# Graph attention on one core: the first pair of row halves as two blocks of one half, and shifts spread without diagonals

### What is the reference?

```python
h = relu(layernorm(x))
Wh, We = h @ W, entity @ W
scores = (Wh @ a1)[:, None] + (We @ a2)[None, :]
e = where(adj > 0, leaky_relu(scores, 0.2), -9e15)
x = x + elu(softmax(e, axis=1) @ entity + h)
h = relu(layernorm(x))
x = x + (adj == 1) @ h + h
```

### Which lines change?

The first pair becomes two blocks of one half each. A step of such a block still fills 1024 columns, but with two entity tiles of 512 rows each: 16 steps per block, so the number of steps stays 128, and VectorE and ScalarE issue two instructions per step there. The first block needs 8 chunks instead of 16. Its sums come out in four parts (two halves of the lanes, two blocks), which TensorE adds with the matrices `both` and `four`. The order of the preparation changes as well: the score limits ahead of the centring, the entities' sums after the first class sums, the third and fourth normed pairs after the reading. For every block, the shift is spread by matmuls with a repeated column as weights and the identity as moving data, instead of by a product of ones with diagonals that VectorE built.

```diff
-HALVES = (2, 2, 2, 2)
+HALVES = (1, 1, 2, 2, 2)
-PIECE_AT = (47, 51, 57, 61, 67, 71, 79, ...
+PIECE_AT = (49, 53, 59, 63, 69, 73, 79, ...
...
 # shifts
-                for i in range(0, s, SUB):
-                    v.tensor_tensor(vd[:, i:i + SUB], eyeb[:].unsqueeze(1).to_broadcast([P, SUB, P]),
-                                    vb[:, 2, i:i + SUB].unsqueeze(2).to_broadcast([P, SUB, P]),
-                                    ALU.mult).then_inc(vd_ready, 1)
 # v_rows
-                t.matmul(bank_s(b, i), onesb[:], vd[:, i * SUB:(i + 1) * SUB].rearrange("p c k -> p (c k)"),
-                         start=True, stop=True).then_inc(vrow_ps, 1)
+                for c in range(SUB):
+                    k = i * SUB + c
+                    mm = t.matmul(bank_s(i)[:, c * P:(c + 1) * P], vb[:, 2, k:k + 1].to_broadcast([P, P]), eyeb[:],
+                                  start=True, stop=True)
+                mm.then_inc(vrow_ps, 1)
...
 # a step on VectorE (ScalarE likewise)
+                m = 2 // HALVES[b]
+                for r in range(m):
+                    at = tile_at(b, jt * m + r)
+                    e = jt % 2 * 2 * HALF + r * HALF
+                    y = v.scalar_tensor_tensor(out=yp[:, n % YS, r * HALF:r * HALF + W], in0=s8b[:, pair(b) % 2, cols(b)],
+                                               scalar=t8neg[:, at:at + 1], in1=am[:, (chunk0[b] + c) % RING, e:e + W],
+                                               op0=ALU.max, op1=ALU.add)
...
 # sums_out on ScalarE
+                if single(b):
+                    if b == 0:
+                        act.wait_ge(esp_ready, 1)
+                    sc.copy((tm, rs)[b][:], dens).then_inc(den_sb, 2)
+                    sc.copy((ta, num)[b][:], acc2(b)).then_inc(num_sb, 2)
+                    return
...
+            def combined():   # TensorE
+                ...
+                for s in range(2):
+                    t.matmul(pb[s * D:(s + 1) * D, 3], both, (ta, num)[s][:], start=True, stop=True,
+                             tile_position=(0, s * D))
+                for s in range(2):
+                    at = D + 32 * s
+                    mm = t.matmul(turned[at:at + 32], four, (tm, rs)[s][:], start=True, stop=True, tile_position=(0, at))
+                mm.then_inc(comb_ps, 1)
...
 # TensorE ahead of the loop
-            for p in range(NP):
-                t.matmul(pb[:, p], centre, xs[:, p], start=True, stop=True).then_inc(x0_ps, 1)
-            variance(0)
             pe.wait_ge(wrow_sb, 1)
             pe.wait_ge(w1_sb, 1)
             pe.wait_ge(m2_ready, 1)
             t.transpose(turned[0:2, 2 * P:3 * P], m2[:, 0:2], eyef).then_inc(m2t_ps, 1)
             ...
-            for p in range(1, NP):
-                variance(p)
+            pe.wait_ge(ld_x, 16)
+            centred_first(0)
+            centred_first(1)
+            variance(0)
+            centred_first(2)
+            variance(1)
+            centred_first(3)
+            variance(2)
+            variance(3)
             deviation(0)
-            deviation(1)
             pe.wait_ge(gtab_ready, 1)
+            for k in range(2):
+                biggest(0, k)
+            s_rows(0)
+            s_cols(0)
+            biggest(0, 2)
             pe.wait_ge(ld_ent, 16)
+            pe.wait_ge(s8_ready, 2)
             ... # the entities' sums, 16 matmuls
-            biggest(0, 0)
+            deviation(1)
+            for k in range(3, NQ):
+                biggest(0, k)
             deviation(2)
-            biggest(0, 1)
+            turn(0, 0)
+            v_rows(0, 0)
             deviation(3)
             ...
```

More of the change, by code:

```diff
@@ L75, in graph_layers, with block_at, single, pair @@
     NC = chunk0[NB]
-    STEPS_ALL = NB * NT
+    NC_STEPS = [NT * m // 2 for m in HALVES]
+    start_of = [sum(NC_STEPS[:b]) for b in range(NB + 1)]
+    STEPS_ALL = start_of[NB]
     def width(b):
         return HALVES[b] * HALF
+    def block_at(n):
+        b = max(b for b in range(NB) if start_of[b] <= n)
+        return b, n - start_of[b]
+    def single(b):
+        return HALVES[b] == 1
+    def pair(b):
+        return first[b] // 2
+    def cols(b):
+        return slice(first[b] % 2 * HALF, first[b] % 2 * HALF + width(b))
     def tile_at(b, jt):
@@ L335, in unit_of, with natural @@
         def unit_of(j):
[L336 to L347, removed]
+            return j // 2 + 1
+        def natural(p):
+            at = slice(p * 2 * SUB, (p + 1) * 2 * SUB)
+            return rs.rearrange("p (t d) -> p t d", d=D), at
         OWN = [v for v, (p, j) in enumerate(ORDER) if j // 2 == p]
@@ L434, in _ @@
                     load(q)
-            for q in range(16, RING):
+            for q in range(16, 18):
                 load(q)
@@ L456, in _ @@
             g.tensor_tensor(esp[:, 1], esp[:, 1], esum[:, 1], ALU.add).then_inc(esp_ready, 1)
+            for q in range(18, RING):
+                load(q)
             def deviations(b):
@@ L485, in _ @@
                     u += 1
-                if b >= 1 and jt == FIN[b - 1]["vs"] + 1:
-                    deviations(b - 1)
+                if b >= 2 and jt == FIN[b - 2]["vs"] + 1:
+                    deviations(b - 2)
                 for w in OWN:
@@ L492, in _ @@
                 own(w)
-            deviations(NB - 1)
+            deviations(NP - 1)
             for w in OWN[6:]:
@@ L505, in _, with s_rows @@
             sc.copy(eyeb[:], eyef).then_inc(eyeb_ready, 1)
[L507 to L512, removed]
+            def s_rows(p):
+                if p >= 2:
+                    act.wait_ge(y_made, start_of[p])
+                for i in range(2):
+                    act.wait_ge(srow_ps, 2 * p + i + 1)
+                    sc.copy(s8b[:, p % 2, i * HALF:(i + 1) * HALF], bank_s(i)).then_inc(s8_ready, 1)
             def v_rows(b, h):
@@ L516, in v_rows @@
                 act.wait_ge(vrow_ps, h + 1)
-                if b >= 2 and i == 0:
+                if b >= 3 and i == 0:
                     act.wait_ge(am_ready, chunk0[b - 1])
                     act.wait_ge(lone_ready, b - 1)
-                sc.copy(vx[:, b % 2, i * HALF:(i + 1) * HALF], bank_s(b, i)).then_inc(vx_ready, 1)
+                at = h % 2 * HALF
+                sc.copy(vx[:, pair(b) % 2, at:at + HALF], bank_s(i)).then_inc(vx_ready, 1)
             def sums_out(b):
[L523 to L527, removed]
+                act.wait_ge(pv_done, start_of[b + 1])
+                if single(b):
[4 more added lines that the diff above has]
+                    return
+                p = pair(b)
+                act.wait_ge(inv_ps, p)
+                act.wait_ge(a_ready, p)
+                act.wait_ge(h_ready, p)
                 sc.copy(inv, dens[D:P, :]).then_inc(den_sb, 1)
@@ L530, in sums_out @@
                 sc.copy(num[:], acc2(b)).then_inc(num_sb, 2)
+            def combined():
+                act.wait_ge(comb_ps, 1)
+                sc.copy(inv, turned[D:P]).then_inc(inv_in, 1)
+                sc.copy(num[:], pb[:, 3]).then_inc(comb_sb, 1)
             def negatives(b):
@@ L577, in s_cols @@
                 sc.copy(s8c[:, at].rearrange("p (u s c) -> p u c s", s=2, c=SUB),
-                        pb[:, 3, at].rearrange("p (u c s) -> p u c s", c=SUB, s=2)).then_inc(s_col, 1)
+                        bank_c(pairs.start)[:, at].rearrange("p (u c s) -> p u c s", c=SUB, s=2)).then_inc(s_col, 1)
+            s_rows(0)
+            s_cols(range(0, 1))
             act.wait_ge(esum_ps, 1)
             sc.copy(ta[:, 0:4 * (D + 1)], turned[:, 0:4 * (D + 1)]).then_inc(esum_sb, 1)
-            s_rows(0, 0)
@@ L594, in _ @@
+                for r in range(m):
+                    y = yp[:, n % YS, r * HALF:r * HALF + width(b)]
+                    at = tile_at(b, jt * m + r)
+                    e = sc.activation(y, y, ACT.Exp, bias=tbias[:, at:at + 1])
+                e.then_inc(exp_done, 1)
                 if n == COLS_AT[-1] + 1:
                     s_cols(range(1, NP))
[L596 to L599, removed]
+                if b >= 1 and jt == 1:
+                    sums_out(b - 1)
@@ L613, in _ @@
                 if b + 1 < NB:
-                    for i, h in enumerate(range(first[b + 1], first[b + 2])):
-                        if jt == SROWS[b][i] + 1:
-                            s_rows(b + 1, h)
+                    if b >= 1 and jt == SROWS[b] + 1:
+                        s_rows(b)
+                    for h in range(first[b + 1], first[b + 2]):
                         if jt == VROWS[b] + 1:
@@ L619, in _ @@
             sums_out(NB - 1)
[L620 to L624, removed]
+            negatives(NP - 1)
+            squares(NP - 1)
+            variances(NP - 1)
+            highs(NP - 1)
+            middles(NP - 1)
         @block.vector
@@ L684, in read_sums @@
                 W = width(b)
-                sums = pa[:, 0:HALVES[b]].rearrange("p k i -> p (k i)").bitcast(I32)
+                k = first[b] % 2
```

(107 more changed lines are left out.)

234 lines of the change are left out of this document (117 added, 117 removed).

### What did one profiled run look like?

How to read it: one execution, slowest core, us unless ns; L and a number is a source line. 1 busy time by engine, 2 the same in 40 slices (tenths; PEclk the granted TensorE clock), 3 DMA queues, 4 the chain that set the end, 5 groups by cost and what they waited for, 6 DMA issues and landing times.

```text
span 406.3 us, 5556 instructions
## 1 busy us (share of the span) xinstructions
PE 350.4 (86%) x2291; PEld 124.7 (31%) x2295; DVE 304.3 (75%) x303; ACT 183.1 (45%) x206; POOL 112.2 (28%) x165
## 2 busy tenths in 40 slices
PE   0568535999887779999898999997989999999996
PEld 0244211323121113233232332332323333334564
DVE  3282069968999998988999879699997899833211
ACT  1130114645646566744476556535556456532100
POOL 4189901101102114134311131202013199000500
PEclk9977955999999999999999999999999999999999
DMA  7999999875858987775598967999999990000011
GB/s 221 238 213 212 214 213 213 138 128 106 154 105 116 169 129 123 123 137 92 97 146 133 149 104 120 99 100 96 108 89 107 107 98 2 2 2 0 2 53 52
DMA packets 15848, 47.85 MB, mean 118 GB/s; under 512 B 1552, under 2 KB 1616, under 8 KB 15568
## 3 DMA queue, kind: packets, MB, share of 16 engines
q0 software_dynamic: 14656, 44.05, 71.1%
q1 hardware_dynamic: 1168, 3.46, 2.3%
HBM read 111.46 MB, written 1.05 MB: 277 GB/s over the span
## 4 chain that ended last, share of the span: by engine, by line
PE 51%; DVE 27%; issue 6%; POOL 6%; another core or an unknown queue 3%; ACT 3%; DMA 3%; SPq 1%; DVEq 0%; ACTq 0%
PE pb L1077 17%; DVE yp L819 15%; PE pb L1005 9%; PE pb L1092 8%; PE pa L1005 8%; DVE am L735 7%; DMA xs<-xt 3%; ACT yp L593 2%; POOL yp L425 2%; POOL rstd L424 2%; PE pa L926 2%; PE pa L906 2%; PE pb L1016 1%; PE pa L970 1%
## 5 line engine op out<-in xcount | busy, mean ns | idle before, releaser
L593 ACT ACTIVATE yp<-yp,tbias 128x1024 f32<-128x1024 f32 x128 | 146.3, 1149 | 112.6 <-DVE yp L819 110.6
L819 DVE SCALAR_TENSOR_TENSOR yp<-s8b,t8neg,am 128x1024 f32<-128x1024 f32 x128 | 160.9, 1295 | 15.3 <-PE pb L1092 14.7
L1077 PE MATMUL pb<-yp,enta 128*64 128x512 f32 x512 | 136.1, 617 | 24.3 <-ACT yp L593 23.4
L387 POOL DMA_DIRECT2D am<-adj_t x64 | 35.2, 557 | 151.7 <-DVE yp L819 151.3
L735 DVE TENSOR_TENSOR am<-am,vx 128x4096 uint16<-128x4096 uint16 x32 | 73.6, 2299 | 2.2 <-ACT vx L520 1.4
L1092 PE MATMUL pb<-yp,onesf 128*32 128x512 f32 x512 | 68.3, 605 | 0.1
L1077 PEld LDWEIGHTS pb<-yp,enta 128*64 128x64 f32 x512 | 29.1, 136 | 93.8 <-ACT yp L593 68.2
L1005 PE MATMUL pb<-am,h 128*64 128x512 bf16 (+1 forms) x432 | 55.1, 379 | 0.0
L1005 PEld LDWEIGHTS pb<-am,h 128*64 128x64 bf16 x432 | 26.3, 110 | 39.5 <-issue 28.7
L396 POOL DMA_DIRECT2D am<-adj_t x16 | 11.5, 717 | 61.6 <-DVE yp L819 61.6
L1005 PE MATMUL pa<-am,h 128*64 128x512 fp8e4 x240 | 28.2, 380 | 0.0
(11 more groups left out here) (145 smaller groups left out, 259.4 us busy)
## 6 DMA issues: line engine op xcount, KB each, us to landing
am<-adj_t POOLq DMA_DIRECT2D x80, 512.0 KB, 7.7
edge<-adj_t POOLq DMA_DIRECT2D x4, 512.0 KB, 10.3
enta<-ent SPq DMA_DIRECT2D x1, 1040.0 KB, 5.2
xs<-xt SPq DMA_DIRECT2D x1, 1024.0 KB, 11.1
out<-yp SPq DMA_DIRECT2D x4, 256.0 KB, 2.0
mats<-eye SPq DMA_DIRECT2D x1, 256.0 KB, 6.7
wt_sb<-w_t SPq DMA_DIRECT2D x1, 32.0 KB, 2.2
a_sb<-a_cols SPq DMA_DIRECT2D x1, 0.5 KB, 2.1
```

Of the source, the lines that this page charges most:

```text
L387: pool.dma_start(am[:, q % RING], adj_t[q]).then_inc(landed[q % RING], 16)
L593: sc.activation(y, y, ACT.Exp, bias=tbias[:, at:at + 1]).then_inc(exp_done, 1)
L819: v.scalar_tensor_tensor(out=yp[:, n % YS, 0:W], in0=s8b[:, b % 2, 0:W], scalar=t8neg[:, at:at + 1], in1=am[:, (chunk0[b] + c) % RING, jt ...
L1077: t.matmul(acc2(b)[s * D:(s + 1) * D, :], enta[:, tile_at(b, jt), 0:D], yp[:, n % YS, s * HALF:(s + 1) * HALF], start=(jt == 0), stop=(jt ...
```

### What were the times without the change?

| | before |
|---|---|
| median of 3 runs | 409.32 us (408.3 to 410.26) |
| profiled execution, own time | 408.06 us |
| its span | 406.3 us |
| TensorE matmul busy | 350.4 us (86%) |
| VectorE busy | 304.3 us (75%) |
| ScalarE busy | 183.1 us (45%) |
| GpSimd busy | 112.2 us (28%) |
| DMA moved, 20 to 50 us | 213 to 214 GB/s |
| TensorE clock granted, 50 to 60 us | 0.50 of full speed |
| TensorE clock granted, from 75 us | 1.00 |

### What was expected?

The prediction took VectorE as the limit in the first pair's loop and TensorE as busy 49.67 of 50 us afterwards. Its terms, -10 + 2.4 + 1 - 1.5 = -8.1 us, gave 401.2 us, range 397 to 407.

### Did it help?

Run time went down by 2.4%.

| | before | after |
|---|---|---|
| median | 408.81 us (407.92 to 410.26, 4 runs) | 399.47 us (397.26 to 403.67, 4 runs) |
| ratio to before | | 0.9757, interval 0.9724 to 0.9791 |
| profiled execution, its span | 408.06, 406.3 us | 403.67, 401.9 us |
| TensorE matmul busy | 350.4 us | 352.1 us |
| VectorE busy | 304.3 us | 301.5 us |

The medians of all four runs differ by 9.3 us. One of the changed kernel's runs, the traced one at 403.67 us, counts as a slow run, so the ratio goes by the other three: 2.4% faster, about 10 us (398.5 against 408.8). The trace tells where time went inside that execution, and the starts of its stages are those of a late one.

A forecast was written before the change was run, and what follows sets the result against it.

The forecast's parts named there:

- The transfer no longer sets the start: Preparation: with eight chunks sufficing, the transfer releases the class sums some 20 us earlier; TensorE's queue then sets the start.
- A start near 53 us, 10 us earlier: Loop start: reading at 43 to 44 us, then 7 to 8 us instead of 8.9 to the first shift; minus 10.
- Splitting a step costs VectorE almost nothing: First pair's loop: two halves of 512 columns are reduced in a pitch of 1.20 us, as one step of 1024.
- The second half's work inside the loop, plus 2.4 us: First pair's loop: second half's sums, maxima, shifts and flags add 3.6 us, the diagonals' 1.2 us go: plus 2.4.
- About 1 us for TensorE's extra sums and the copies at the boundary: At the new boundary between the first pair's halves: these add about 1 us, partly hidden.
- Later savings, 1.5 us at the end: Later: inverse loses one addition (0.7), two blocks their diagonals (1.2 each); half of 3.1 us may reach the end.
- The strongest way to slower: Esum and deviation work delays the start to 58, boundary stalls TensorE, plus 8 in all: 412 us; slower: 0.07.

### Why the time came out inside the range, and which steps missed

The kernel went from 408.8 to 399.5 us (ratio 0.9757); 401.2 had been forecast, in a range of 397 to 407. The main cause is the one forecast: the loop starts earlier, at 50.35 instead of 63.18 us in the traces, because the first block needs 8 of 16 mask chunks and the preparation no longer waits for the rest. With the first block made to wait for all 16 chunks again, and nothing else changed, the first step moved back to 60.85 us and the kernel took 414.3 us, 13.7 more than the changed kernel on the same chip (400.6, its highest run left out). The forecast did not have the second condition, TensorE's new order, without which nothing of the gain is left.

**The transfer no longer sets the start: right.** The last class sums wait for no DMA in the changed kernel; in the kernel before they waited 3.6 us for one and came at 50.5.

**A start near 53 us, 10 us earlier: the direction right, the size too small.** The traced start is 12.8 us earlier. The reading began at 41.73 instead of the estimated 43 to 44, and from there to the first put took 5.6 instead of 7 to 8 us. The forecast had GpSimd's last deviation in the way; in the diff the new order puts it behind the class sums and the reading. How much that order is worth the forecast did not see: with TensorE's old order restored in the changed kernel, the first step came at 55.20 and the kernel took 408.8 us, level with the kernel before. So, each with the diagonals gone, the new order without the shorter transfer starts the loop 2.3 us earlier, the shorter transfer without the new order 8.0, and both together 12.8. In the kernel with the later puts, told below, whose preparation is the changed kernel's, it was 17.7 us (first step at 45.51). The 8.0 us only pay the costs below, and the gain appears with both.

**Splitting a step costs VectorE almost nothing: wrong.** This step rested on two reductions of 512 columns taking a pitch of 1.20 us, as one step of 1024 does. But those read PSUM and write four columns, and the step's operation reads and writes full rows in SBUF; which of these differences counts, no run shows. Four halves take 2.65 us where two whole steps take 2.40, so a step costs 1.325 instead of 1.20 us, and 32 steps cost 4.0 us; the busy time of the group rose from 39.5 to 43.6 us. The Trainium skill, in "VectorE: DVE Perf Modes", section "The TRN2 errata — SBUF-src ops pay a fixed extra latency per instruction", has this as a fixed cost of every instruction that a large tile pays once. The trace agrees: doubling the instructions on the same data costs 10%, even at 512 columns.

**The second half's work inside the loop, plus 2.4 us: right.** Reading 1.4, maxima and shifts 2.05, flags 0.2 make 3.6 us, and 1.2 us of diagonals are gone.

**About 1 us for TensorE's extra sums and the copies at the boundary: not seen in that stage.** The first pair's loop is 5.7 us longer. The split steps (4.0) and the second half's work (2.4) make 6.4; VectorE's waits for TensorE fell from 5.3 to 3.4 us, and a wait of 1.0 us for ScalarE's copy of the next shift came in. The 5.7 us are used up without this term. What TensorE's extra sums cost in the second pair's block, where they stand, was not taken apart.

**A term of the sum was missing: the pieces of the second product.** The change starts the first six of them two steps later. They read masks without the shift, so VectorE's put into those chunks waits for them, 3.74 and 2.22 us in the second pair's block, which grew from 75.4 to 79.4 us. With these places alone moved in the kernel before, the same two waits appeared, the block took 79.5 us, and the kernel 414.5 us instead of 408.7. With the shifts of that block put two steps later in the changed kernel, the waits were gone, the block took 73.1 us, and the kernel 394.9 us, 5.7 less than the changed kernel on the same chip. The new places stand in the diff; the forecast's sum has no term for who waits for these pieces.

**Later savings, 1.5 us at the end: about right.** The third block and the rest of the span are 0.7 and 0.6 us shorter. The missing diagonals were worth more than the forecast gave them: alone, in the kernel before, they took it from 408.3 to 405.0 us, with 0.9 us in the second block and 1.3 in the third. In the changed kernel the second block's part is hidden by the waits for the pieces, and the third block shows half of its part. The change also moves later loads, class sums and readings by some steps, and no run takes these apart.

That the sum came so close is in part luck, because its misses offset each other. In the traces the start brought 2.8 us more than forecast; split steps (4.0) and pieces (4.05) cost 8 us that were not in it. So the traced execution ended only 4.4 us below that of before, where 8.1 had been forecast, while the medians differ by 9.3. The remaining difference is most likely a still earlier start in other executions: the kernel with the later puts, whose preparation is the same, was traced with its first step at 45.5 us. It is not shown, since the changed kernel itself was traced only with starts at 50.35 and 49.82 us. The strongest way to slower, a start at 58 us with stalls in several places, did not come about.

### What carries over to other kernels?

When a loop's first pass is cut so that it needs less data, look for the next thing that sets its start and move that too: here the cut without the new order was worth nothing at the end, because it only paid for its own costs in the loop, and with it 2.4%. Price a split instruction by one with the same kind of operands, not by one of the same width. And when work that reads a buffer moves later in a tuned schedule, even by two steps, look up who overwrites that buffer: the wait appears on the engine that overwrites it, not on the one that moved.

### What did the runs show of the hardware that was not expected?

TensorE ran the same matmuls at two speeds in the preparation, and the column of the granted clock does not tell them apart. Windows of the changed kernel (start and end, busy us and instructions of the engines, then clock, DMA share and GB/s):

```profile
18.00:22.00 4.00, 4.00 (x14) 2.73 (x12) 2.07 (x7) 1.16 (x3) 1.67 (x2) 1.00 1.06 213
22.00:26.00 4.00, 4.00 (x15) 2.97 (x14) 0.00 (x0) 1.15 (x3) 3.77 (x6) 1.00 1.07 215
```

and of the kernel with the later puts, which has the same preparation:

```profile
18.00:22.00 4.00, 4.00 (x21) 2.61 (x19) 2.19 (x7) 1.72 (x6) 1.95 (x3) 1.00 1.06 213
22.00:26.00 4.00, 3.25 (x21) 2.13 (x20) 0.00 (x0) 1.92 (x6) 3.84 (x5) 0.98 1.07 214
```

With 1.00 granted in both, one ran 14 matmuls in the first stretch and the other 21. One centring on its own, two instructions, took 2.05 us in the changed kernel:

```profile
19.80 2.05 PE L1089 MATMUL pb<-xs,mats 128*128 128x512 f32 x2
```

and 1.10 us in the other:

```profile
19.45 1.10 PE L1092 MATMUL pb<-xs,mats 128*128 128x512 f32 x2
```

That is nearly the factor of two between 1.2 and 2.4 GHz. The four matmuls of a deviation say the same. In the changed kernel they took 1.97 us with 1.00 granted:

```profile
29.32 1.97 PE L936 MATMUL pb<-yp,onesf 128*64 128x512 f32 x4
```

They took just as long in the kernel before, where the window from 26 to 30 us has 0.50 granted,

```profile
27.28 1.97 PE L885 MATMUL pb<-yp,onesf 128*64 128x512 f32 x4
```

and 1.08 us in the changed kernel ten microseconds later. The slow pace comes with a first step at 50.35 us, and in the second trace of the changed kernel (14 matmuls from 18 to 22 us, a centring in 2.06 us) at 49.82; the kernel with the later puts has it at 45.51. The kernel that waits for all 16 chunks ran its preparation at the fast pace (26 matmuls from 18 to 22 us), and so did the one with the old order (the eight matmuls of its first variance took 0.95 us, against 1.70 in the changed kernel). This is the likely reason why their times lie further above the changed kernel's than the starts of the first trace say. The Trainium skill, in "TensorE: Matmul & The Clock Gate", section "Seeing it yourself", warns that the recorded clock events of this chip have been seen to be unreliable. These traces agree: the matmuls' durations fit half speed, and the recorded 1.00 does not. Why the speed differed is not settled here.
